# The last four steps written out and the first steps rearranged in a software-pipelined attention and channel-mix layer

## The chip, the cores and the metric

The kernel runs on one NeuronCore of a Trainium2 chip. Its engines are TensorE (PE), VectorE (DVE), ScalarE (ACT), GpSimd (POOL) and SyncE (SP), which here only issues DMAs. The metric is the device time of one execution in microseconds. Three timed runs of the kernel before gave 675.87, 676.71 and 678.83 us; the median is 676.71 us.

## The reference

Everything is float32; x is 4 x 2048 x 256 (batch, sequence, width). Cut to what matters:

```python
def proj(W, b):                                   # (n, heads, s, 16)
    return (einsum('nse,fe->nsf', x, W) + b).reshape(n, s, 16, 16).transpose(0, 2, 1, 3)
Q, K, V = proj(Wq, bq), proj(Wk, bk), proj(Wv, bv)
scores = einsum('nqhd,nkhd->nhqk', Q, K) / 4      # q, k run over the heads, h over the tokens
attn = softmax(scores, axis=-1)                   # a 16 x 16 matrix for each token
out = einsum('nhql,nlhd->nqhd', attn, V).reshape(n, s, e)
x = layernorm(x + einsum('nse,fe->nsf', out, Wo) + bo)
x_prev = x one row earlier, zero in a batch's first row
xr, xk = mu_r*x + (1 - mu_r)*x_prev, mu_k*x + (1 - mu_k)*x_prev
y = layernorm(x + sigmoid(xr @ W_r.T) * (square(relu(xk @ W_k.T)) @ W_v.T))
```

The attention of one token is among its 16 heads. The reshape of `out` hands the 16 heads of 16 neighbouring tokens to 16 rows that lie 128 apart.

## The kernel before

The 8192 tokens are cut into 32 slices of 256, 8 to a batch. A software pipeline runs over steps t from -2 to 35. In step t each engine works on several slices at once: slice p = t+2 is projected (`query`, `key`, `value`); slice r = t+1 has its scores computed a first time to find the row maxima (`score_rows`, `maximum`, `turn_maxima`, `take_maxima`); slice c = t has them computed transposed with the maxima folded in (`score_columns`, `exp`), is weighed with V (`weigh`) and divided by the sums (`take_attention`); slice o = t-1 goes through the output projection and the first layer norm (`turn_attention`, `take_attention_t`, `project_o`, `take_o`, `scales`, `norm1`), and its result is transposed one step later (`turn_x1`, `take_x1_t`); position n = t-3 of the list FEED is fed to the channel mix (`carry`, `differ`, `mix`, `feed_key`, `take_kk`, `square`, `feed_gate`, `take_r`, `feed_value`, `take_vv`, `scales`, `norm2`, `store_y`). FEED gives the first slice of each batch last.

The order of work is that of the code. Every engine has one queue, in which its instructions stand in program order, and every cross-engine dependence is a semaphore wait at the head of a helper. All data DMAs that repeat are issued by SP, in one queue: in a step it issues the load of x, the rows for the residual, four DMAs that spread the projected queries over partitions (`spread(p, 0)`), one store of y, four for the keys (`spread(p, 1)`), eight that gather V back from a DRAM copy (`load_v`), two that put the maxima into the query tile (`spread_maxima`), and one that stores V to DRAM (`store_v`). SP waits at each of them for its semaphore before it goes on.

PSUM has eight banks: `s_ps` takes four, for the scores and then the weighed values, and `bank_a` (query, value, feed key), `bank_b` (key, feed gate, feed value), `bank_c` (all work of slice o) and `bank_d` (transposed maxima) take one each. `score_rows(r)` overwrites `s_ps` and so waits for `take_attention(c)`. A matmul of 128x128 by 128x256 appears as two MATMUL records in the trace, so a projection of four calls is a group of eight records.

In the first steps most of the stages have nothing to do yet, and in steps 31 to 35 slices run out: step 31 attends slice 31, step 32 projects its output, step 33 transposes it, and the channel mix of positions 28 to 31 stands in steps 31 to 34, with a first layer norm still between them. The places that matter are PE's loop (L387 to L426), with `query` at L280, `value` and `project_o` at L272, scores at L322, the weighing at L350; SP's loop (L246 to L263), with `load_v` at L193 and `spread_maxima` at L220; DVE's `maximum` at L537 and `take_attention` at L544 and L548; ACT's `take_maxima` at L441 and `norm1` at L457; POOL's `square` at L680.

Of the kernel before, what the change touches and what calls it, by code (L numbers as in the profile page):

```python
# [5 lines left out]
ALU = mybir.AluOpType  # L6
# [30 lines left out]
LAST = SLICES + 4  # L37
# [14 lines left out]
def build(nc, x_tok, x_t, wqk_t, wv_t, wo_t, wr_t, wkk_t, wvv_t, b_qk, bv, bo, mu_r, mu_k, out):  # L52
    v_dram = nc.dram_tensor("v_dram", [SLICES, P, 2, E], F32).ap()

    with ExitStack() as ctx:
# [65 lines left out]
        s_ps = ps("s_ps", TILES)  # L121
        bank_a, bank_b, bank_c, bank_d = ps("bank_a"), ps("bank_b"), ps("bank_c"), ps("bank_d")
# [53 lines left out]
        def _(sp):  # L176
# [7 lines left out]
            def load_v(a):  # L184
                if a >= 2:
                    sp.wait_ge(weighed, a - 1)
                if a < 2:
                    sp.wait_ge(cleared, a + 1)
                sp.wait_ge(v_stored, (a + 1) * DMA)
                for t in range(TOK):  # L190
                    side, own = divmod(t, TOK_SIDE)
                    first = own * GROUPS + side * HALF
                    sp.dma_start(vp[a % 2][t * HEADS:(t + 1) * HEADS, :, :, side * WIDE:side * WIDE + D].rearrange("h u b d -> h (u b) d"),  # L193
                                 v_dram[a][first:first + HALF, :, :].rearrange("u b (h d) -> h (u b) d", d=D)
                                 ).then_inc(v_loaded[a % 2], DMA)
# [50 lines left out]
            for t in range(-2, LAST):  # L246
# [15 lines left out]
                if p < SLICES:  # L262
                    store_v(p)  # L263
            for i in range(2):
                sp.wait_ge(y_stored[i], DMA * SLICES // 2)

        @block.tensor
        def _(pe):
# [91 lines left out]
            def project_o(a):  # L360
                pe.wait_ge(at_taken, a + 1)
                rows_by(bank_c, attn_t, "wo", o_ready)
# [26 lines left out]
            for t in range(-2, LAST):  # L389
# [5 lines left out]
                if projects:  # L395
                    query(p)
                if finishes:
# [25 lines left out]
                if ranks:  # L423
                    turn_maxima(r)
                if feeds:
                    feed_value(n, 1)  # L426

        @block.scalar
        def _(act):
# [19 lines left out]
            def take_attention_t(a):  # L449
                act.wait_ge(at_ready, a + 1)  # L450
                act.wait_ge(o_ready, a)
                nc.scalar.activation(flat(attn_t), bank_c[:, :], ACT.Copy).then_inc(at_taken, 1)  # L452
# [40 lines left out]
            for t in range(-2, LAST):  # L493
# [5 lines left out]
                if projects:  # L499
                    take_projection(p, 0, bank_a, q_ready, q_taken)  # L500
                if finishes:
# [12 lines left out]
                if ranks:  # L514
                    take_maxima(r)

        @block.vector
        def _(dve):
# [39 lines left out]
            def take_o(a):  # L558
# [3 lines left out]
                nc.vector.tensor_tensor(flat(z), bank_c[:, :], flat(xb), ALU.add).then_inc(z_ready, 1)  # L562
# [4 lines left out]
            def mix(n):  # L567
                dve.wait_ge(diff_ready, n + 1)
                dve.wait_ge(kk_ready, n)
                dve.wait_ge(r_ready, n)  # L570
                x1t = x1t_of(FEED[n])
                for i, dst in ((1, xk), (0, xr)):
                    for ch in range(ECH):
                        for e in range(2):
                            own = slice(e, 2 * TOK, 2)
                            nc.vector.scalar_tensor_tensor(  # L576
# [160 lines left out]
```

## Time and profile before

| | us |
|---|---|
| median of three timed runs | 676.71 |
| the profiled execution's own time | 680.84 |
| its span (first to last instruction) | 679.0 |
| PE busy | 619.6 (91%) |
| DVE busy | 394.5 (58%) |
| ACT busy | 262.6 (39%) |
| POOL busy | 213.2 (31%) |

The page splits the span into 40 slices of 17 us and gives each one digit for the busy tenths of an engine (9 is 90% or more); PEclk is the clock that the chip granted to TensorE, in tenths of full speed.

```profile
PE   4687799999999999999999999999999999997753
...
PEclk9997999999999999999999999999999999999878
```

PE is filled from the sixth slice to the thirty-sixth. It is not in the first five, some 85 us, and in the last four.

### The profile page before, as it was taken

The numbers are of one execution on the slowest core, as the hardware profiler recorded it, in microseconds if no ns is written. First come the engines' busy times: TensorE is split into PE (matmuls) and PEld (weight loads), VectorE is DVE, ScalarE is ACT, GpSimd is POOL, SyncE is SP. The second block draws the span as 40 slices with busy tenths as digits, with TensorE's granted clock in tenths as the row PEclk, the third lists the DMA queues.
The fourth block names the chain that finished last, engine by engine and source line by source line (L and its number), as shares of the span: only waits on it lengthen the run. The fifth ranks groups of instructions, "written<-read, shape, count | busy, mean of one in ns | idle before, by whom it ended". The sixth has DMA issues, their size and how long they took to land.

```text
span 679.0 us, 28394 instructions
## 1 busy us (share of the span) xinstructions
PE 619.6 (91%) x12320; PEld 528.6 (78%) x12320; DVE 394.5 (58%) x816; ACT 262.6 (39%) x482; POOL 213.2 (31%) x395
## 2 busy tenths in 40 slices
PE   4687799999999999999999999999999999997753
PEld 3566678888888888888888788888888888876542
DVE  3434347666666666776665556766656666675441
ACT  1122344443344444434433344444434444433211
POOL 0001123333332333233333243333333233334331
PEclk9997999999999999999999999999999999999878
DMA  8543434444444545444454444444544455432001
GB/s 232 125 100 62 97 89 102 88 108 105 101 89 91 111 107 111 106 93 99 109 108 85 81 105 108 108 87 106 107 98 90 92 111 111 90 69 41 15 16 31
DMA packets 199579, 64.24 MB, mean 95 GB/s; under 512 B 144160, under 2 KB 186656, under 8 KB 199456
## 3 DMA queue, kind: packets, MB, share of 16 engines
q1 hardware_dynamic: 199136, 61.39, 42.3%
q8 instruction: 97, 1.59, 1.0%
q10 hardware_dynamic: 320, 1.05, 0.6%
q14 instruction: 26, 0.21, 0.1%
HBM read 27.27 MB, written 16.78 MB: 65 GB/s over the span
## 4 chain that ended last, share of the span: by engine, by line
PE 86%; issue 4%; SPq 3%; DVE 2%; DMA 2%; ACT 1%; POOL 1%; ACTq 0%; POOLq 0%
PE bank_a L280 17%; PE bank_b L272 16%; PE s_ps L322 14%; PE s_ps L350 9%; PE bank_b L280 9%; PE bank_a L272 9%; PE bank_c L272 7%; PE bank_c L293 4%; SPq L193 1%; SPq L213 1%; DMA bv_row<-bv 1%; ACT probs L446 1%; PE bank_d L336 1%; DMA qp<-max_t 1%; DVE xk L576 0%
## 5 line engine op out<-in xcount | busy, mean ns | idle before, releaser
L537 DVE TENSOR_REDUCE maxima<-s_ps 128x32 f32<-128x2048 f32 x32 | 73.3, 2292 | 126.2 <-PE s_ps L322 126.2
L652 POOL TENSOR_SCALAR var_eps<-mean_var 128x2 f32<-128x2 f32 x64 | 18.0, 281 | 195.5 <-issue 191.8
L446 ACT ACTIVATE probs<-s_ps 128x2048 f32<-128x2048 f32 x32 | 60.2, 1882 | 35.7 <-PE s_ps L322 35.7
L280 PE MATMUL bank_a<-xk,wkk_sb 128*128 128x256 f32 x256 | 67.0, 407 | 7.1 <-DVE xk L576 7.1
L280 PE MATMUL bank_a<-xt,wqk_by_parity 128*128 128x256 f32 x256 | 63.3, 391 | 10.1 <-DVE b_col L609 8.3
L350 PEld LDWEIGHTS s_ps<-vp,probs 128*64 128x64 f32 x2048 | 62.5, 138 | 11.3 <-issue 11.0
L272 PE MATMUL bank_b<-wvv_sb,k_act 128*128 128x256 f32 x256 | 65.6, 388 | 5.2 <-POOL k_act L680 2.9
L272 PE MATMUL bank_a<-wv_sb,xt 128*128 128x256 f32 x256 | 66.3, 404 | 2.3 <-issue 2.3
L457 ACT ACTIVATE x<-z,shift,rstd 128x256 f32<-128x256 f32 x56 | 30.5, 593 | 97.0 <-POOL shift L657 97.0
L350 PE MATMUL s_ps<-vp,probs 128*64 128x34 f32 x2048 | 66.3, 225 | 0.4
L280 PE MATMUL bank_b<-xt,wqk_by_parity 128*128 128x256 f32 x256 | 65.0, 397 | 0.5 <-issue 0.5
L322 PE MATMUL s_ps<-qp,kp 32*64 32x64 f32 x4096 | 52.8, 233 | 10.8 <-DMA qp<-max_t 5.8
L322 PEld LDWEIGHTS s_ps<-kp,qp 32*64 32x64 f32 x4096 | 47.7, 130 | 18.2 <-issue 18.2
L272 PE MATMUL bank_b<-wr_sb,xr 128*128 128x256 f32 x256 | 61.6, 384 | 0.0
L272 PE MATMUL bank_c<-wo_sb,attn_t 128*128 128x256 f32 x256 | 60.8, 380 | 0.7 <-ACT attn_t L452 0.7
L322 PEld LDWEIGHTS s_ps<-qp,kp 32*64 32x64 f32 x4096 | 47.8, 132 | 17.0 <-issue 10.1
L280 PEld LDWEIGHTS bank_a<-xt,wqk_by_parity 128*128 128x128 f32 x256 | 47.6, 196 | 16.5 <-issue 11.1
L280 PEld LDWEIGHTS bank_a<-xk,wkk_sb 128*128 128x128 f32 x256 | 48.2, 198 | 14.8 <-DVE xk L576 7.7
L322 PE MATMUL s_ps<-kp,qp 32*64 32x64 f32 x4096 | 52.7, 232 | 7.6 <-DVE attn L548 3.8
L441 ACT ACTIVATE max_t<-bank_d 32x128 f32<-32x128 f32 x32 | 8.5, 266 | 132.1 <-PE bank_d L336 132.1
L272 PEld LDWEIGHTS bank_b<-wvv_sb,k_act 128*128 128x128 f32 x256 | 47.1, 195 | 15.2 <-POOL k_act L680 5.6
L272 PEld LDWEIGHTS bank_a<-wv_sb,xt 128*128 128x128 f32 x256 | 47.7, 196 | 9.8 <-issue 2.1
(64 smaller groups left out, 938.3 us busy)
## 6 DMA issues: line engine op xcount, KB each, us to landing
xt<-x_t SPq DMA_DIRECT2D x32, 256.0 KB
q_raw<-full SPq DMA_DIRECT2D x128, 64.0 KB
k_raw<-full SPq DMA_DIRECT2D x128, 64.0 KB, 3.0
v_dram<-v_sb SPq DMA_DIRECT2D x32, 256.0 KB, 2.2
vp<-v_dram SPq DMA_DIRECT2D x256, 32.0 KB, 2.7
xrow<-x_tok SPq DMA_DIRECT2D x32, 256.0 KB
y_out<-y SPq DMA_DIRECT2D x32, 256.0 KB
qp<-max_t SPq DMA_DIRECT2D x64, 8.0 KB
```

What stands on the lines that cost most here:

```text
L193: sp.dma_start(vp[a % 2][t * HEADS:(t + 1) * HEADS, :, :, side * WIDE:side * WIDE + D].rearrange("h u b d -> h (u b) d"), v_dram[a][first: ...
L213: sp.dma_start(raw[j][a % 2][i * ROWS:(i + 1) * ROWS:2, :, :, :].rearrange("d h g t -> d (h g t)"), full[j][:, i, :, :, :].rearrange("p c ...
L272: mm = nc.tensor.matmul(dst[:, i * E:(i + 1) * E], lhs[:, c, i * P:(i + 1) * P], w[name][:, c, :], start=(c == 0), stop=(c == ECH - 1))
L280: mm = nc.tensor.matmul(dst[:, f * SLICE:(f + 1) * SLICE], cols_of(c, f), rhs[:, c, :], start=(c == 0), stop=(c == ECH - 1))
L293: mm = nc.tensor.transpose(dst[:, ch * SLICE + t * P:ch * SLICE + (t + 1) * P], src[:, t, ch * P:(ch + 1) * P], ident[:, :])
L322: mm = nc.tensor.matmul(s_ps[side * SIDE:(side + 1) * SIDE, first:first + SIDE], group_of(stationary, a, i, g, b), group_of(moving, a, i, ...
L350: mm = nc.tensor.matmul(s_ps[b * SIDE:(b + 1) * SIDE, first:first + SIDES * WIDE], probs[:, u % TILES, u // TILES * 2 + b, :], vp[a % 2][: ...
L441: nc.scalar.activation(max_t[:, :], bank_d[0:GROUPS, 0:P], ACT.Copy).then_inc(mt_taken, 1)
L446: nc.scalar.activation(probs[:, :, :, :].rearrange("p i g n -> p (i g n)"), s_ps[:, :], ACT.Exp).then_inc(exp_done, 1)
L457: nc.scalar.activation(x1_of(a)[:, e, :], z[:, e, :], ACT.Identity, bias=shift[:, e:e + 1], scale=rstd[:, e:e + 1]).then_inc(x1_ready, 1)
L537: nc.vector.tensor_reduce(maxima[:, :, :], s_ps[:, :].rearrange("p (i g n) -> p i g n", i=TILES, g=IN_TILE), AX.X, ALU.max).then_inc(max_d ...
L652: nc.gpsimd.tensor_scalar(ve[:, :], mv[:, :, 1], EPS, None, ALU.add).then_inc(ready, 1)
```

## The change

Two stretches of the program are reordered; no arithmetic is added or removed.

**The end.** The loops now stop after step 30, and what steps 31 to 35 did is written out in one sequence per engine. Slice 31's attention is transposed into the first bank of `s_ps` and projected into the second (`s_first`, `s_second`), so that it needs no wait for `bank_c`; both come in right after `feed_key(28)`, and the transpose of slice 30's result comes between them. `mix` is split in `mix_key` and `mix_gate`. DVE takes slice 31's output before it mixes for position 29, and mixes for a position before it finishes the one before it (`take_vv`). POOL computes the first layer norm's scales for slice 31 ahead of the squaring for position 29, and the difference for position 31 ahead of the squaring for position 30. SP issues the rows of slice 31 and then the five last stores of y.

**The beginning.** SP loads x for slice 1 ahead of the value weights and bias. In steps -2 to 2, SP stores V before it gathers, and gathers V in two halves of four DMAs, with `spread_maxima` between them; in step -1 the keys' spread and the store of V come after all that. In steps 0 to 2, PE runs `value` right after `weigh` and ahead of `score_rows`, DVE takes it ahead of `maximum`, and the transpose of the maxima moves from the end of the step to the next one, behind its `query`; ACT's copy of the maxima moves the same way, behind its copy of the queries.

SP in step -1, from the load of x for slice 2 to the gather of V for slice 0, before:

```order
L181 DMA xt<-x_t 128x2x256
L213 DMA q_raw<-full 16x8x128 x4
L213 DMA k_raw<-full 16x8x128 x4
L193 DMA vp<-v_dram 16x32x16 x8
L220 DMA qp<-max_t 4x8x64 x2
```

and of the change:

```order
L182 DMA xt<-x_t 128x2x256
L214 DMA q_raw<-full 16x8x128 x4
L194 DMA vp<-v_dram 16x32x16 x4
L221 DMA qp<-max_t 4x8x64 x2
L194 DMA vp<-v_dram 16x32x16 x4
L214 DMA k_raw<-full 16x8x128 x4
```

The spread of the keys has gone from ahead of the gather of V (`vp`) to behind it, and the maxima (`qp<-max_t`) stand after four of the eight gathers.

PE from the weighing of slice 1 in step 1 to the transposed scores of slice 2 in step 2, before:

```order
L350 MATMUL s_ps<-vp,probs 64x34 x32
L322 MATMUL s_ps<-kp,qp 64x64 x64
L272 MATMUL bank_a<-wv_sb,xt 128x256 x4
L336 MATMUL bank_d<-ident,maxima 32x128
L293 MATMUL bank_c<-ident,x_held 128x128 x4
L280 MATMUL bank_a<-xt,wqk_by_parity 128x256 x4
L293 MATMUL bank_c<-ident,attn 128x128 x4
L322 MATMUL s_ps<-qp,kp 64x64 x64
```

and of the change:

```order
L366 MATMUL s_ps<-vp,probs 64x34 x32
L288 MATMUL bank_a<-wv_sb,xt 128x256 x4
L338 MATMUL s_ps<-kp,qp 64x64 x64
L309 MATMUL bank_c<-ident,x_held 128x128 x4
L296 MATMUL bank_a<-xt,wqk_by_parity 128x256 x4
L352 MATMUL bank_d<-ident,maxima 32x128
L309 MATMUL bank_c<-ident,attn 128x128 x4
L338 MATMUL s_ps<-qp,kp 64x64 x64
```

The value projection (`bank_a<-wv_sb,xt`) has moved ahead of the scores for the maxima (`s_ps<-kp,qp`), and the maxima's transpose (`bank_d<-ident,maxima`) behind the next query projection.

PE from the feed of position 28 (`bank_a<-xk`, feed key) to that of position 30, before:

```order
L280 MATMUL bank_a<-xk,wkk_sb 128x256 x4
L272 MATMUL bank_b<-wr_sb,xr 128x256 x4
L272 MATMUL bank_b<-wvv_sb,k_act 128x256 x4
L293 MATMUL bank_c<-ident,x_0 128x128 x4
L293 MATMUL bank_c<-ident,attn 128x128 x4
L272 MATMUL bank_c<-wo_sb,attn_t 128x256 x4
L280 MATMUL bank_a<-xk,wkk_sb 128x256 x4
L272 MATMUL bank_b<-wr_sb,xr 128x256 x4
L272 MATMUL bank_b<-wvv_sb,k_act 128x256 x4
L293 MATMUL bank_c<-ident,x_1 128x128 x4
L280 MATMUL bank_a<-xk,wkk_sb 128x256 x4
```

and of the change:

```order
L296 MATMUL bank_a<-xk,wkk_sb 128x256 x4
L309 MATMUL s_ps<-ident,attn 128x128 x4
L309 MATMUL bank_c<-ident,x_0 128x128 x4
L288 MATMUL s_ps<-wo_sb,attn_t 128x256 x4
L288 MATMUL bank_b<-wr_sb,xr 128x256 x4
L288 MATMUL bank_b<-wvv_sb,k_act 128x256 x4
L296 MATMUL bank_a<-xk,wkk_sb 128x256 x4
L309 MATMUL bank_c<-ident,x_1 128x128 x4
L288 MATMUL bank_b<-wr_sb,xr 128x256 x4
L288 MATMUL bank_b<-wvv_sb,k_act 128x256 x4
L296 MATMUL bank_a<-xk,wkk_sb 128x256 x4
```

The transpose and projection of slice 31's attention (now in `s_ps`) stand behind the feed key of position 28 and no longer behind its feed value, and the transpose of its result (`x_1`) stands inside the feed of position 29.

The diff, cut to its core:

```diff
-LAST = SLICES + 4
+FULL = SLICES - 1
...
+        s_first, s_second = s_ps[:, 0:512], s_ps[:, 512:1024]
...
-            def load_v(a):
+            def load_v(a, sides=range(SIDES)):
...
+            load_x(1)
             load_w("wv", wv_loaded)
             sp.dma_start(bv_row[:, :], bv.rearrange("(o f) -> o f", o=1).broadcast_to([P, E])).then_inc(wv_loaded, DMA)
-            load_x(1)
...
-            for t in range(-2, LAST):
+            for t in range(-2, FULL):
...
                 if p < SLICES:
                     spread(p, 0, q_taken)
+                if t < 3:
+                    if t != -1:
+                        spread(p, 1, k_taken)
+                        store_v(p)
+                    if 0 <= r:
+                        load_v(t + 1, (0,))
+                        spread_maxima(r)
+                        load_v(t + 1, (1,))
+                    if t == -1:
+                        spread(p, 1, k_taken)
+                        store_v(p)
+                    continue
...
+            load_rows(SLICES - 1)
+            for n in range(SLICES - 5, SLICES):
+                store_y(n)
...
-            def turn_attention(a):
+            def turn_attention(a, bank=bank_c):
                 pe.wait_ge(attn_done, a + 1)
-                pe.wait_ge(xt_taken, 2 * a)
-                to_columns(bank_c, attn[a % 2][:, :, :].rearrange("p (e u) d -> p e (u d)", e=2), at_ready)
+                if bank is bank_c:
+                    pe.wait_ge(xt_taken, 2 * a)
+                to_columns(bank, attn[a % 2][:, :, :].rearrange("p (e u) d -> p e (u d)", e=2), at_ready)
...
+                if 1 <= t <= 3:
+                    turn_maxima(c)
                 if finishes:
...
                     weigh(c)
+                if p == 0:
+                    pe.wait_ge(wv_loaded, N_WV_DMAS * DMA)
+                if 0 <= t < 3:
+                    value(p)
...
-                if projects:
-                    if p == 0:
-                        pe.wait_ge(wv_loaded, N_WV_DMAS * DMA)
+                if projects and not 0 <= t < 3:
                     value(p)
                 if feeds:
                     feed_value(n, 0)
-                if ranks:
+                if ranks and not 0 <= t < 3:
                     turn_maxima(r)
                 if feeds:
                     feed_value(n, 1)
+            a, n = SLICES - 1, SLICES - 4
+            turn_x1(a - 2)
+            turn_attention(a - 1)
+            score_columns(a)
+            project_o(a - 1)
+            weigh(a)
+            feed_key(n)
+            turn_attention(a, s_first)
+            turn_x1(a - 1)
+            project_o(a, s_second)
+            feed_gate(n)
+            feed_value(n, 0)
+            feed_value(n, 1)
+            feed_key(n + 1)
+            turn_x1(a)
+            feed_gate(n + 1)
+            feed_value(n + 1, 0)
+            feed_value(n + 1, 1)
+            for m in (n + 2, n + 3):
+                feed_key(m)
+                feed_gate(m)
+                feed_value(m, 0)
+                feed_value(m, 1)
...
+            a, n = SLICES - 1, SLICES - 4
+            take_x1_t(a - 2)
+            take_attention_t(a - 1)
+            exp(a)
+            norm2(n - 1)
+            norm1(a - 1)
+            take_attention_t(a, s_first)
+            take_kk(n)
+            take_x1_t(a - 1)
+            take_r(n)
+            norm1(a)
+            take_kk(n + 1)
...
+                if 0 <= t < 3:
+                    take_v(p)
                 if ranks:
                     maximum(r)
-                if projects:
+                if projects and not 0 <= t < 3:
                     take_v(p)
+            a, n = SLICES - 1, SLICES - 4
+            take_vv(n - 1)
+            mix_key(n)
+            mix_gate(n)
+            take_o(a - 1)
+            take_attention(a)
+            take_o(a, s_second)
+            mix_key(n + 1)
+            mix_gate(n + 1)
+            take_vv(n)
...
+            add_bias(a)
+            square(n)
+            carry(a - 1)
+            differ(n + 1)
+            scales(mean_var, var_eps, rstd, shift, ln1_step, ln1_ready, x1_ready, a)
+            square(n + 1)
...
```

## Rows read from the trace of the kernel before

**Rows 1.** Page, part 4: shares of the chain that ended last, by engine.

```profile
PE 86%; issue 4%; SPq 3%; DVE 2%; DMA 2%; ACT 1%; POOL 1%; ACTq 0%; POOLq 0%
```

**Rows 2.** Timeline, PE, filling: start us, length, line, op, [idle before <-releaser].

```profile
16.65 1.97 PE L280 MATMUL bank_a<-xt,wqk_by_parity 128*128 128x256 f32 x8 [0.94 <-DVE v_sb L523]
...
32.34 2.10 PE L322 MATMUL s_ps<-qp,kp 32*64 32x64 f32 x128 [4.73 <-DMA qp<-max_t]
...
34.37 2.90 PE L280 MATMUL bank_b<-xt,wqk_by_parity 128*128 128x256 f32 x8
...
48.77 1.81 PE L322 MATMUL s_ps<-qp,kp 32*64 32x64 f32 x128 [1.10 <-DMA qp<-max_t]
...
52.34 1.89 PE L272 MATMUL bank_c<-wo_sb,attn_t 128*128 128x256 f32 x8
...
54.16 2.06 PE L350 MATMUL s_ps<-vp,probs 128*64 128x34 f32 x64
...
57.50 1.43 PE L322 MATMUL s_ps<-kp,qp 32*64 32x64 f32 x110 [1.28 <-DVE attn L548]
...
61.14 0.68 PE L322 MATMUL s_ps<-kp,qp 32*64 32x64 f32 x18 [2.21 <-issue]
...
61.76 3.78 PE L272 MATMUL bank_a<-wv_sb,xt 128*128 128x256 f32 x8
...
69.00 1.14 PE L322 MATMUL s_ps<-qp,kp 32*64 32x64 f32 x82
...
71.68 0.75 PE L322 MATMUL s_ps<-qp,kp 32*64 32x64 f32 x46 [1.53 <-issue]
...
83.18 2.79 PE L272 MATMUL bank_a<-wv_sb,xt 128*128 128x256 f32 x8 [2.25 <-issue]
...
89.47 1.29 PE L322 MATMUL s_ps<-qp,kp 32*64 32x64 f32 x101
```

**Rows 3.** Timeline, SP's DMA issues in the filling, same columns.

```profile
22.05 3.32 SPq L213 DMA_DIRECT2D k_raw<-full  x4
...
25.50 4.21 SPq L193 DMA_DIRECT2D vp<-v_dram  x8
...
29.75 1.30 SPq L220 DMA_DIRECT2D qp<-max_t  x2
```

**Rows 4.** Timeline, DVE and ACT, filling: first row maxima, first copy of maxima.

```profile
22.60 2.29 DVE L537 TENSOR_REDUCE maxima<-s_ps 128x32 f32<-128x2048 f32 x1 [1.89 <-PE s_ps L322]
...
25.27 0.27 ACT L441 ACTIVATE max_t<-bank_d 32x128 f32<-32x128 f32 x1 [4.05 <-PE bank_d L336]
```

**Rows 5.** Page, part 6: DMA issues, KB each, median us to landing.

```profile
vp<-v_dram SPq DMA_DIRECT2D x256, 32.0 KB, 2.7
```

**Rows 6.** Timeline, PE, the last five steps, same columns.

```profile
623.36 1.99 PE L280 MATMUL bank_a<-xk,wkk_sb 128*128 128x256 f32 x8
...
627.86 1.96 PE L272 MATMUL bank_b<-wvv_sb,k_act 128*128 128x256 f32 x8 [0.78 <-ACT gate_tanh L476]
...
629.66 0.60 PE L293 MATMUL bank_c<-ident,x 128*128 128x128 f32 x4
...
640.78 3.47 PE L272 MATMUL bank_b<-wvv_sb,k_act 128*128 128x256 f32 x8 [2.88 <-POOL k_act L680]
...
648.10 3.78 PE L280 MATMUL bank_a<-xk,wkk_sb 128*128 128x256 f32 x8 [3.42 <-DVE xk L576]
...
667.18 1.97 PE L272 MATMUL bank_b<-wvv_sb,k_act 128*128 128x256 f32 x8 [0.78 <-ACT gate_tanh L476]
```

**Rows 7.** Timeline, ACT and POOL, the last steps: norm1(30) and one squaring.

```profile
624.80 1.09 ACT L457 ACTIVATE x<-z,shift,rstd 128x256 f32<-128x256 f32 x2 [2.60 <-POOL shift L657]
...
639.69 1.04 POOL L680 TENSOR_TENSOR k_act<-k_relu 128x512 f32<-128x512 f32 x1 [1.68 <-ACT k_relu L471]
```

**Rows 8.** Windows of 10 us: busy us (instructions) per engine, granted PE clock, DMA.

```profile
630.00:640.00 10.00, 6.33 (x31) 4.92 (x29) 6.04 (x19) 4.34 (x9) 4.63 (x11) 1.00 0.11 26
640.00:650.00 10.00, 5.80 (x17) 4.57 (x18) 4.66 (x14) 1.89 (x5) 3.69 (x7) 0.69 0.00 1
```

More of the change, by code:

```diff
@@ L189, in load_v @@
                 sp.wait_ge(v_stored, (a + 1) * DMA)
[L190 to L195, printed above, removed]
+                for side in sides:
+                    for own in range(TOK_SIDE):
+                        t, first = side * TOK_SIDE + own, own * GROUPS + side * HALF
+                        sp.dma_start(vp[a % 2][t * HEADS:(t + 1) * HEADS, :, :, side * WIDE:side * WIDE + D].rearrange("h u b d -> h (u b) d"),
+                                     v_dram[a][first:first + HALF, :, :].rearrange("u b (h d) -> h (u b) d", d=D)
+                                     ).then_inc(v_loaded[a % 2], DMA)
             def load_rows(a):
@@ L388, in _ @@
             pe.wait_ge(scaled, 5)
-            for t in range(-2, LAST):
+            for t in range(-2, FULL):
                 p, r, c, o, n = t + 2, t + 1, t, t - 1, t - 3
@@ L492, in _ @@
             act.wait_ge(scaled, 5)
-            for t in range(-2, LAST):
+            for t in range(-2, FULL):
                 p, r, c, o, n = t + 2, t + 1, t, t - 1, t - 3
@@ L513, in _ @@
                     take_r(n)
-                if ranks:
+                if ranks and not 0 <= t < 3:
                     take_maxima(r)
+            a, n = SLICES - 1, SLICES - 4
[10 more added lines that the diff above has]
+            take_kk(n + 1)
+            take_x1_t(a)
+            take_r(n + 1)
+            norm2(n)
+            take_kk(n + 2)
+            take_r(n + 2)
+            norm2(n + 1)
+            take_kk(n + 3)
+            take_r(n + 3)
+            norm2(n + 2)
+            norm2(n + 3)
         @block.vector
@@ L565, in take_o, with mix, mix_key, mix_gate @@
                 moments(z, stats, mean_var, ln1_step, a)
-            def mix(n):
+            def mix(n, i, dst):
+                x1t = x1t_of(FEED[n])
+                for ch in range(ECH):
+                    for e in range(2):
+                        own = slice(e, 2 * TOK, 2)
+                        nc.vector.scalar_tensor_tensor(
+                            out=dst[:, ch, e * P:(e + 1) * P].rearrange("p (t h) -> p h t", t=TOK), in0=diff[:, ch, :, own],
+                            scalar=mu[:, i, ch:ch + 1], in1=x1t[:, ch, :, own], op0=ALU.mult, op1=ALU.add
+                        ).then_inc(mix_ready, 1)
+            def mix_key(n):
                 dve.wait_ge(diff_ready, n + 1)
                 dve.wait_ge(kk_ready, n)
+                mix(n, 1, xk)
+            def mix_gate(n):
                 dve.wait_ge(r_ready, n)
[L571 to L576, printed above, removed]
-                                out=dst[:, ch, e * P:(e + 1) * P].rearrange("p (t h) -> p h t", t=TOK), in0=diff[:, ch, :, own],
-                                scalar=mu[:, i, ch:ch + 1], in1=x1t[:, ch, :, own], op0=ALU.mult, op1=ALU.add
-                            ).then_inc(mix_ready, 1)
+                mix(n, 0, xr)
             def take_vv(n):
@@ L616, in _ @@
             dve.wait_ge(wv_loaded, N_WV_DMAS * DMA)
-            for t in range(-2, LAST):
+            for t in range(-2, FULL):
                 p, r, c, o, n = t + 2, t + 1, t, t - 1, t - 3
@@ L623, in _ @@
                 if feeds:
-                    mix(n)
+                    mix_key(n)
+                    mix_gate(n)
                 if ranks:
@@ L688, in _ @@
                 pool.wait_ge(identities, n + 1)
-            for t in range(-2, LAST):
+            for t in range(-2, FULL):
                 p, r, c, o, n = t + 2, t + 1, t, t - 1, t - 3
@@ L706, in _ @@
                     add_bias(c)
+            a, n = SLICES - 1, SLICES - 4
+            carry(a - 2)
+            differ(n)
+            scales(mean_var2, var_eps2, rstd2, shift2, ln2_step, ln2_ready, y_ready, n - 1)
+            scales(mean_var, var_eps, rstd, shift, ln1_step, ln1_ready, x1_ready, a - 1)
+            add_bias(a)
[4 more added lines that the diff above has]
+            square(n + 1)
+            carry(a)
+            differ(n + 2)
+            scales(mean_var2, var_eps2, rstd2, shift2, ln2_step, ln2_ready, y_ready, n)
+            differ(n + 3)
+            square(n + 2)
+            scales(mean_var2, var_eps2, rstd2, shift2, ln2_step, ln2_ready, y_ready, n + 1)
+            square(n + 3)
+            scales(mean_var2, var_eps2, rstd2, shift2, ln2_step, ln2_ready, y_ready, n + 2)
+            scales(mean_var2, var_eps2, rstd2, shift2, ln2_step, ln2_ready, y_ready, n + 3)
 def kernel(L0_attn_x, L0_attn_Wq, L0_attn_bq, L0_attn_Wk, L0_attn_bk, L0_attn_Wv, L0_attn_bv, L0_attn_Wo, L0_attn_bo,
```

23 lines of the change are left out of this document (17 added, 6 removed).

## The prediction

> **What bounds the kernel now.** I read the page's shares of the chain first: PE is on 86% of it, and no other engine or queue has more than 4% [rows 1]. Between the two ends the page shows PE busy at 9 tenths or more in every slice and the change moves nothing, so only the ends can pay. Then I read PE's own order of time there, and looked up on the other engines what ended each gap.
>
> In the filling the gaps come from the loop through the maxima: scores, row maxima (2.29 us), transpose and copy, SP's two DMAs, landing, transposed scores. In step -1 PE waits 4.73 us for the maxima [rows 2], and SP is the cause: they were copied at 25.54 (25.27 + 0.27) [rows 4], but SP was still busy with the keys' spread until 25.37 and with eight gathers of V (4.21 us), so they went out at 29.75 and the scores started at 32.34, 2.59 later [rows 2, 3]. PE also waits 1.28 us for `take_attention` behind each weighing, and three gaps of 2.21, 1.53 and 2.25 us have no releaser ("issue") [rows 2].
>
> At the end PE waits for one position of FEED at a time: 0.78 us for the gate, 2.88 us for a squaring, 3.42 us for a mix, and the groups behind such a gap take 3.47 to 3.78 us where 1.96 to 1.99 is usual [rows 6]. The granted clock is 1.00 from 630 to 640 and 0.69 from 640 to 650 [rows 8]: part of that stretch is at 1.2 GHz, where all before was at 2.4.
>
> **The end, step by step.** Nothing changes until `feed_key(28)` ends at 625.35 (623.36 + 1.99) [rows 6]; the last matmul of before ends at 669.15 (667.18 + 1.97) [rows 6]. That is 43.8 us. Of the change, PE has in this stretch
> - 12 groups of eight (one `project_o`, three `feed_key`, four `feed_gate`, four `feed_value`). Start to start such a group takes 1.82 (52.34 to 54.16) [rows 2]: 21.8;
> - 3 transposes of four, 0.60 long and some 0.45 start to start [rows 6]: 1.4;
> - 4 waits of 0.78 for `take_r` between gate and value [rows 6]: 3.1, since in all four the order is still gate, copy, value;
> - the copy of slice 31's transposed attention ahead of `project_o`, mostly beside the transpose of slice 30: 0.2, and 0.3 for where the last pieces end.
>
> Sum 26.8, so PE ends at 652.2 and saves 17.0. What stands behind it (last gated product, statistics, scales, norm, store) is the same 9.85 us as before (679.0 - 669.15).
>
> Each wait that is gone has a successor that must be early enough. `turn_x1(30)` needs `norm1(30)`, done at 625.89 (624.80 + 1.09) [rows 7]; PE gets there at 625.9 behind the transpose of slice 31: 0.1 at most. The squaring, which cost 2.88 since POOL did slice 31's scales first and ACT `norm1(31)` ahead of its copy, now follows `take_kk` at once and is done some 1.8 us (the copy, at most 0.78, and 1.04 [rows 7]) after `feed_key`, before the gate and its wait (1.82 + 0.78). `mix_key(29)` comes behind `take_o(31)` on DVE, near 631.4, and PE wants it at 633. `mix_key(30)` needs `carry` and `differ` behind the squaring, near 639.0; PE wants it at 639.7. That is the tightest, 0.7 us. `mix_key(31)` is near 643.7, wanted at 646. If the 0.7 is gone, a mishap costs what it overruns, 1 us or so, and no more.
>
> The Trainium skill ("TensorE: Matmul & The Clock Gate", section "A second HAM failure mode: psum-queue depth-cycling") warns that short idle spells between groups of matmuls that go round PSUM banks make the clock swing between its levels. The new end is like that, a 0.78 gap every 6 us. The stretch from 623 to 640 has just such gaps and was granted 1.00 in the window that I can read [rows 8]; so the rule does not enter the sum, and stands below as a rival.
>
> **The filling, step by step.**
> - Loading x for slice 1 ahead of the value weights: `query(1)` waits for `v_sb` (0.94), not for x [rows 2], so it gains nothing. The value weights and bias land up to 1 us later; PE has some slack before `score_rows(0)`. I take 0, bounds 0 and +0.4.
> - Step -1: SP has four gathers (half of 4.21) from 22.05 to 24.2, then waits for the copy at 25.54. With the same 2.59 the transposed scores start at 28.2 instead of 32.34: -4.1.
> - Step 0: the keys' spread is now behind the gathers. SP ends the second half at 29.0, the spread at 31.5, and it lands at about 33.8; DVE regroups and then takes the attention until 36.0. `weigh(0)` runs near 31.8 (V's second half lands at 29.0 + 2.7 = 31.7 [rows 5]), `value(2)` fills PE until 35.6, and the scores for the maxima start at 36.1, end at 37.7. SP must in that time issue two spreads, a store, a load, the rows and four gathers: free at 41.0, with the copy ready at 40.8. So the next transposed scores are at 43.6, before 48.77 [rows 2]: -5.2.
> - Steps 1 and 2, from one start of the transposed scores to the next: 1.6 scores, 1.8 key, 1.8 `project_o`, 2.0 weigh, 1.8 value, 1.6 scores, then 5.8 round the maxima (0.1 + 2.29 + 0.65 + 2.59 [rows 3, 4] and 0.2 behind the queries' copy) = 16.4. Before, 20.2 (48.77 to 69.00) and 20.5 (69.00 to 89.47) [rows 2]. But these hold the three gaps "issue" (6.0 us) and groups at the low clock (`value` 3.78 and 2.79, +1.9 and +0.9) [rows 2]. Without them before would be near 16 too: moving `value` up covers the 1.28 wait, but takes 1.8 of work from under the maxima's loop, where PE now idles 3 us or more. So the rearranged order by itself is worth nothing in these steps, and what counts is how much of stalls and low clock comes back. None: 3.8 + 4.0 more saved, -13.0 in all. All three stalls, and 1.5 of low clock behind each of the three idle spells (2.10 for the scores and 2.90 for the key in place of 1.6 and 1.9, as at 32.34 [rows 2]): the steps take 20.1 and 21.7, and 1.5 more is lost after them, -2.5 in all.
>
> No row shows the stalls in the new order; they lie in dense runs of short matmuls, of which the change has as many. I take the end nearer to the rows of before, with part of the low clock avoided: -5.7. Bounds -13 and -2.5.
>
> On the stalls the Trainium skill ("Runtime: NRT & Kernel Launch", section "Instruction fetch mechanics") says that an engine streams its program in blocks and that crossing a block boundary is mostly hidden. If instruction fetch is what these gaps are, the trace does not bear the rule out here: 6.0 us in 25 us stood open. By the rule alone the filling would come to the -13 end.
>
> **Sum.** -17.0 - 5.7 = -22.7. The profiled execution itself took 680.84 against the median of 676.71; both terms are differences, so I take them from the median: 654.0 us (the profiled execution would be about 658).
>
> **Rivals.**
> 1. The filling keeps almost nothing, end as forecast: 676.7 - 17.0 - 1.5 = 658 to 660. For it: the idle spells of 3 us in three steps running, as the one of 4.73 that was followed by a slow key [rows 2]. Against: the 4.1 of step -1 come from SP's queue, whatever the clock does.
> 2. The filling keeps all: 676.7 - 17.0 - 12 = 647.7. For it: the stalls do not recur in most of the run. Against: three in a row in the same kind of code.
> 3. The end loses a part: the clock falls once in it, and three groups take 3.5, +5: 659. For it: what a gap of 2.88 did at 640 [rows 6]; against: no gap over 0.8 is left.
> 4. Slower than before: the low level all through. If PE is at 1.2 GHz in the whole written-out end, its 12 groups cost 1.7 more each (3.5 against 1.8 [rows 6]) and the transposes 1, so the stretch takes 48.2 instead of 43.8, +4.4; in the filling four more groups at 3.5 turn -2.5 into +4.3: 685. It decides from ten of the twelve slow groups on, where the end's gain is gone. The psum rule above would have it so; the window from 630 to 640 speaks against it.
>
> **How the numbers follow.** Forecast 654.0: 0.55, with its own range 651 to 657.5. Rival 1: 0.17. Rival 2: 0.14. Rival 3: 0.11. Rival 4: 0.02, and 0.01 for a mishap that brings no change. The range takes the forecast and most of rivals 1 to 3: 648 to 660. A measurement of this kernel can tell about 0.5% (3.4 us) from no change; all cases but the last two are faster by more: 0.97, 0.01, 0.02.
>
> **What would show it.** In the changed profile: transposed scores of slice 0 near 28 and of slice 1 near 44; SP idle ahead of the first maxima; PE's idle ahead of the transposed scores 3 us or more in steps 1 to 3; the transposed scores of slice 3 between 77 and 87; groups of 1.8 throughout the end with gaps of 0.8 after each gate only; PE's last matmul about 27 us after `feed_key(28)`, and 9.9 us behind it. A gap ahead of `feed_key(30)`, or a granted clock under 0.95 in the last 40 us of PE, would make the end's term wrong; transposed scores of slice 3 later than 87 the filling's.

## The result

| | us |
|---|---|
| before, median of 4 | 677.77 (675.87 to 681.05) |
| changed, median of 4 | 660.57 (659.04 to 662.27) |
| ratio | 0.9742, 95% interval 0.9691 to 0.9793 |
| profiled execution, changed | 661.84, span 659.8 |

The change takes 17.2 us off, where 22.7 was forecast, and the time lies 0.6 us outside the range of 648 to 660. The kernel before stood at 677.77 by then, 1.1 above the 676.71 from which the forecast was taken. Here and below a ratio is close to that of the means with the slowest runs of the kernel before left out, and so not always that of the two medians shown. The page of the changed kernel, its engine rows and the shares of the chain (before: [rows 1]):

```profile
PE   4868889999999999999999989999999999999883
...
PEclk9988889999999999999999999999999999999998
...
PE 89%; issue 3%; DMA 2%; SPq 2%; DVE 1%; ACT 1%; POOL 0%; ACTq 0%; POOLq 0%; DVEq 0%
```

The last four slices of PE have gone from 7 7 5 3 to 9 8 8 3, and the clock no longer falls before the last one. The first four read 4 8 6 8 and are as uneven as before, and the clock reads 8 in four slices there, from 33 to 99 us, where before it read 7 in one.

**The end.** Timeline of PE, changed kernel (start us, length, line, op, [idle before <-releaser]); it answers to [rows 6]:

```profile
621.26 1.99 PE L296 MATMUL bank_a<-xk,wkk_sb 128*128 128x256 f32 x8
623.09 0.60 PE L309 MATMUL s_ps<-ident,attn 128*128 128x128 f32 x4
623.84 0.66 PE L309 MATMUL bank_c<-ident,x 128*128 128x128 f32 x4 [0.15 <-ACT x L501]
624.38 1.99 PE L288 MATMUL s_ps<-wo_sb,attn_t 128*128 128x256 f32 x8
...
628.87 1.97 PE L288 MATMUL bank_b<-wvv_sb,k_act 128*128 128x256 f32 x8 [0.78 <-ACT gate_tanh L520]
...
647.90 1.97 PE L288 MATMUL bank_b<-wvv_sb,k_act 128*128 128x256 f32 x8 [0.78 <-ACT gate_tanh L520]
```

The transpose and projection of slice 31 stand right behind the feed key of position 28, every group of eight takes 1.89 to 1.99, and of the gaps only those of 0.78 ahead of the four feed values remain, and one of 0.15. From the end of `feed_key(28)` (623.25) to the last matmul's (649.87) it is 26.6 us, where before it was 43.8 and the forecast 26.8.

**The filling.** The same view of the first steps, to be read beside [rows 2]:

```profile
28.82 1.59 PE L338 MATMUL s_ps<-qp,kp 32*64 32x64 f32 x128 [0.46 <-DMA qp<-max_t]
...
38.85 1.90 PE L338 MATMUL s_ps<-kp,qp 32*64 32x64 f32 x128 [2.39 <-DVE attn L616]
40.69 3.19 PE L296 MATMUL bank_a<-xt,wqk_by_parity 128*128 128x256 f32 x8
...
47.35 2.27 PE L338 MATMUL s_ps<-qp,kp 32*64 32x64 f32 x128 [2.93 <-DMA qp<-max_t]
49.55 3.78 PE L296 MATMUL bank_b<-xt,wqk_by_parity 128*128 128x256 f32 x8
...
66.36 1.97 PE L338 MATMUL s_ps<-qp,kp 32*64 32x64 f32 x128 [2.67 <-DMA qp<-max_t]
68.26 3.06 PE L296 MATMUL bank_b<-xt,wqk_by_parity 128*128 128x256 f32 x8
...
85.78 1.59 PE L338 MATMUL s_ps<-qp,kp 32*64 32x64 f32 x128 [2.70 <-DMA qp<-max_t]
...
94.64 1.99 PE L296 MATMUL bank_a<-xk,wkk_sb 128*128 128x256 f32 x8
```

The transposed scores start at 28.82, 47.35, 66.36 and 85.78 for slices 0 to 3, against 32.34, 48.77, 69.00 and 89.47: 3.5 us are won in step -1, and 1.4 are left of them a step later. Behind each of the idle spells of 2.7 to 2.9 us a group takes 3.06 to 3.78. In this pair of executions the feed key of position 0 comes 3.05 us earlier (94.64 against 97.69); how little that means is what the experiments show.

SP's queue in the same stretch, from the second half of V's gather for slice 0 to the maxima of slice 1 (it answers to [rows 3]):

```profile
27.72 1.96 SPq L194 DMA_DIRECT2D vp<-v_dram  x4
29.73 3.80 SPq L214 DMA_DIRECT2D k_raw<-full  x4
33.57 0.59 SPq L226 DMA_DIRECT2D v_dram<-v_sb  x1
34.20 1.29 SPq L182 DMA_DIRECT2D xt<-x_t  x1
...
38.93 3.07 SPq L214 DMA_DIRECT2D k_raw<-full  x4
...
42.73 2.03 SPq L194 DMA_DIRECT2D vp<-v_dram  x4
44.92 1.23 SPq L221 DMA_DIRECT2D qp<-max_t  x2
```

From 27.72 to 46.15 SP has no rest of 0.2 us or more. The keys' spread takes 3.80 us for four DMAs and the load of x 1.29. The maxima go out at 44.92, and two things were ready only just before that: SP, which issued the last of the four gathers until 44.76, and the maxima's own copy by ACT, which ended at 44.89. The chain of work in order of time (start us, length, what) names what PE waited for at 38.85:

```profile
32.93 3.39 DMA k_raw<-full
...
36.35 0.04 DVE kp L599
...
37.30 0.42 DVE wvv_sb L704
```

The keys landed 3.39 us after their last issue began, DVE regrouped them and still had the halving of the feed's value weights (0.42) ahead of the attention. So in this execution the late keys made PE's scores, its query and the copy of the maxima late, just when SP's own queue came free; which of the two sets the time, numbers 2 and 5 tell.

### The profile page after: what moved, and what is told of

It reads as the page before. It is cut to its first block, busy times and chain, and to the rows that moved or that the text cites. A ratio compares the mean times of both kernels' runs of the same rounds, so it can differ in the third digit from the quotient of the medians.

```text
span 659.8 us, 28397 instructions
## 1 busy us (share of the span) xinstructions
PE 615.1 (93%) x12320; PEld 525.5 (80%) x12320; DVE 394.7 (60%) x816; ACT 262.1 (40%) x482; POOL 212.1 (32%) x395
## 4 chain that ended last, share of the span: by engine, by line
PE 89%; issue 3%; DMA 2%; SPq 2%; DVE 1%; ACT 1%; POOL 0%; ACTq 0%; POOLq 0%; DVEq 0%
PE bank_a L296 17%; PE bank_b L288 17%; PE s_ps L338 15%; PE bank_b L296 10%; PE s_ps L366 9%; PE bank_a L288 8%; PE bank_c L288 8%; PE bank_c L309 4%; DMA bv_row<-bv 1%; DMA qp<-max_t 1%; DVE maxima L605 1%; PE bank_d L352 1%; DMA k_raw<-full 1%; SPq L214 0%; SPq L221 0%
## 5 line engine op out<-in xcount | busy, mean ns | idle before, releaser
L296 PE MATMUL bank_b<-xt,wqk_by_parity 128*128 128x256 f32 x256 | 69.1, 416 | 0.7 <-issue 0.7
L288 PE MATMUL bank_b<-wvv_sb,k_act 128*128 128x256 f32 x256 | 64.1, 381 | 3.2 <-ACT gate_tanh L520 3.1
L288 PE MATMUL bank_a<-wv_sb,xt 128*128 128x256 f32 x256 | 63.7, 392 | 0.0
L296 PE MATMUL bank_a<-xk,wkk_sb 128*128 128x256 f32 x256 | 63.5, 391 | 0.0
L630 DVE TENSOR_TENSOR z<-bank_c,xb 128x512 f32<-128x512 f32 x31 | 21.4, 691 | 59.4 <-PE bank_c L288 59.4
L296 PEld LDWEIGHTS bank_b<-xt,wqk_by_parity 128*128 128x128 f32 x256 | 49.2, 202 | 9.5 <-issue 1.1
L288 PEld LDWEIGHTS bank_c<-wo_sb,attn_t 128*128 128x128 f32 x248 | 48.2, 195 | 7.2
```

The costliest lines, as they stand in the source:

```text
L288: mm = nc.tensor.matmul(dst[:, i * E:(i + 1) * E], lhs[:, c, i * P:(i + 1) * P], w[name][:, c, :], start=(c == 0), stop=(c == ECH - 1))
L296: mm = nc.tensor.matmul(dst[:, f * SLICE:(f + 1) * SLICE], cols_of(c, f), rhs[:, c, :], start=(c == 0), stop=(c == ECH - 1))
L630: nc.vector.tensor_tensor(flat(z), bank[:, 0:2 * E], flat(xb), ALU.add).then_inc(z_ready, 1)
```

## The experiments

Each kernel was timed beside the kernel before on the same chip (numbers 1 to 4 on one chip, 5 to 8 on a second, 9 to 11 on a third); the median and the ratio to the kernel before are given, with its 95% interval, then one execution's trace. "Filler" is matmuls whose results nobody reads.

**1. The end alone.** The changed kernel with the filling of before (order of SP, PE, ACT and DVE, and the load of x; where the conditions are negated, the test is dropped).

```diff
-                if t < 3:          # SP
+                if False:
-                if 1 <= t <= 3:    # PE, ACT
+                if False:
-                if 0 <= t < 3:     # PE, DVE
+                if False:
```

> The written-out end with the filling steps as they were. Theory A (the end carries all of the gain, the rearranged filling is worth about nothing): ratio to the kernel before 0.974, about 660 us, the same as the full change. Theory B (the filling is worth the 3 us by which the two profiles differ at feed_key(0), 97.69 against 94.64): about 663, and 2 to 4 us slower than the full change. Both expect PE's last matmul 26.6 us after feed_key(28) ends.

660.21 us, ratio 0.9758 (0.9706 to 0.9810): the full change's time without its filling, theory A. PE in the filling:

```profile
50.29 1.73 PE L338 MATMUL s_ps<-qp,kp 32*64 32x64 f32 x128 [0.70 <-DMA qp<-max_t]
...
66.13 1.14 PE L338 MATMUL s_ps<-qp,kp 32*64 32x64 f32 x82
68.01 0.75 PE L338 MATMUL s_ps<-qp,kp 32*64 32x64 f32 x46 [0.75 <-issue]
...
79.54 3.44 PE L288 MATMUL bank_a<-wv_sb,xt 128*128 128x256 f32 x8 [1.75 <-issue]
...
94.72 1.99 PE L296 MATMUL bank_a<-xk,wkk_sb 128*128 128x256 f32 x8
```

In the old order this execution brings the feed key of position 0 at 94.72, not at 97.69. Its step from 50.29 to 66.13 has no gap without a releaser and no slow group and takes 15.8 us, the next one with 0.75 and 1.75 us of gaps and a slow `value` 20.1.

**2. The filling alone.** The changed kernel with `FULL = SLICES + 4` and the written-out sequences deleted.

> The rearranged filling with the old last five steps. Theory A: ratio 1.00, within 1 us of the kernel before. Theory B: 3 us faster, 0.9955. My prediction had it 5.7 us faster, 0.9915.

676.62 us, ratio 1.0001 (0.9969 to 1.0033). The rearranged filling is worth 0, and by the interval at most 2.2 us either way. Theory A holds.

Its trace also tells what holds the maxima of slice 1 (PE, ACT's copy of the maxima, SP):

```profile
47.20 2.27 PE L335 MATMUL s_ps<-qp,kp 32*64 32x64 f32 x128 [5.14 <-DMA qp<-max_t]
43.19 0.25 ACT L459 ACTIVATE max_t<-bank_d 32x128 f32<-32x128 f32 x1
44.77 1.21 SPq L221 DMA_DIRECT2D qp<-max_t  x2
```

Here PE's scores and query were earlier and at full clock, and the copy was done at 43.44, 1.45 us sooner than in the changed kernel's trace; the maxima still left only at 44.77, when SP had issued all that stood ahead of them, and PE idled 5.14 us. So SP's queue is enough to keep the transposed scores of slice 1 at 47.2.

**3. PE kept busy in the filling.** The changed kernel with filler in PE's idle spells of the first steps.

```diff
+            def keep_busy(calls):
+                for _ in range(calls):
+                    nc.tensor.matmul(bank_b[:, 0:E], wqk_by_parity[:, 0, 0, 0, :], w["wqk"][:, 0, 0:E], start=True, stop=True)
...
                 if attends:
+                    if 1 <= t <= 3:
+                        pe.wait_ge(k_taken, 2 * p)
+                        keep_busy(6)
                     score_columns(c)
...
+                if t == 0:
+                    pe.wait_ge(k_taken, 2 * (p + 1))
+                    keep_busy(2)
                 if ranks:
                     score_rows(r)
```

> The full change with matmuls of no use in PE's idle spells of the filling: six calls of 128x256 ahead of the transposed scores in steps 1 to 3, two ahead of the scores for the maxima in step 0. Theory A (half of what the filling's order wins is given back by matmuls at the low clock behind these spells): query, scores and key behind the spells go from 3.2, 2.3 and 3.8 us to 1.9, 1.6 and 2.0, and feed_key(0) starts 4 to 6 us earlier than 94.64. Theory B (the loop through the maxima sets the pace and a faster PE only waits longer): less than 1.5 us.

654.23 us, ratio 0.9659 (0.9616 to 0.9703): by the medians 6.3 us faster than the full change, by the ratios 5.6; against numbers 1 and 4, on the same chip, 6.0 and 7.0. PE, first the filler, then the real work:

```profile
43.23 2.76 PE L406 MATMUL bank_b<-wqk_sb,wqk_by_parity 128*128 128x256 f32 x12
46.47 1.59 PE L338 MATMUL s_ps<-qp,kp 32*64 32x64 f32 x128 [0.48 <-DMA qp<-max_t]
47.99 1.99 PE L296 MATMUL bank_b<-xt,wqk_by_parity 128*128 128x256 f32 x8
...
62.96 1.59 PE L338 MATMUL s_ps<-qp,kp 32*64 32x64 f32 x128
...
79.42 1.59 PE L338 MATMUL s_ps<-qp,kp 32*64 32x64 f32 x128
...
86.58 1.99 PE L296 MATMUL bank_a<-xk,wkk_sb 128*128 128x256 f32 x8
```

The window from 40 to 50 us of this kernel and of the changed kernel (busy us and instructions per engine, then granted clock and DMA; [rows 8] has the columns):

```profile
40.00:50.00 10.00, 8.89 (x163) 7.31 (x163) 4.22 (x3) 3.58 (x5) 1.27 (x1) 1.00 0.56 105
```

```profile
40.00:50.00 10.00, 7.07 (x192) 5.98 (x179) 4.20 (x3) 1.80 (x5) 1.26 (x1) 0.67 0.53 95
```

With the filler the granted clock is 1.00 in every window from 30 us on, the key behind the scores takes 1.99 instead of 3.78, and both full steps take 16.5 us (46.47, 62.96, 79.42), the 16.4 that the prediction worked out for the new order. The feed key of position 0 comes at 86.58, 8 us earlier than in the changed kernel's trace: theory A, and more than the 4 to 6 us that it had. Start to start, the transposed scores and the key behind the waits take 3.35 here (46.47 to 49.82) and 5.77, 4.80 and 4.94 in the changed kernel's steps 1 to 3.

**4. The keys' spread first in step -1.** In SP's block for the first steps `spread(p, 1, k_taken)` stands first for every t, and `store_v(p)` last in step -1.

> The full change, but in step -1 SP issues the keys' spread ahead of the gathers of V, as in all other steps. Theory A (the spread, issued at 29.73 to 33.53 and landed at 36.35, makes DVE regroup late and PE wait 2.39 us for take_attention; this was the step that the prediction had at 33.8): maxima go out about 1 us later (27.4), the transposed scores of slice 0 start near 29.9, the spread lands before 29, the 2.39 us wait goes down to about 0.3, weighing waits for V instead, and the scores of slice 1 start 1 to 2 us earlier than 38.85. Theory B (V's gather is as late as the keys): they start at 38.8 again.

661.19 us, ratio 0.9762 (0.9702 to 0.9822), the full change's within the noise.

PE:

```profile
31.42 2.26 PE L337 MATMUL s_ps<-qp,kp 32*64 32x64 f32 x128 [2.96 <-DMA qp<-max_t]
...
39.96 1.65 PE L337 MATMUL s_ps<-kp,qp 32*64 32x64 f32 x128
...
47.06 1.74 PE L337 MATMUL s_ps<-qp,kp 32*64 32x64 f32 x128 [2.23 <-DMA qp<-max_t]
```

The wait for `take_attention` is gone, but the scores of slice 1 start at 39.96, not 1 to 2 us earlier than 38.85: the maxima left 2.6 us later (28.91), and PE, behind a wait of 2.96, ran the transposed scores (2.26) and the key (2.51) slowly and began the weighing at 36.05 instead of 32.48. Theory A has the wait right and the start wrong; theory B has the start nearer, by another cause than its own. The next transposed scores are at 47.06, as in the changed kernel (47.35), and once more SP's gathers (until 44.43) and the copy (until 44.59) were done together, so this run does not say which of them holds the maxima.

**5. ACT issues the keys' spread of steps -1 to 2.**

```diff
                 if projects:
                     take_projection(p, 1, bank_b, k_ready, k_taken)
+                    if -1 <= t < 3:
+                        spread_keys(p)       # the four DMAs of spread(p, 1), issued by ACT
```

SP keeps only the keys' spread of step -2.

> The full change with the keys' spread of steps -1 to 2 issued by ACT behind its own copy, in place of SP. Theory A (in step 0 SP's queue sets the time of the maxima: from 27.72 to 44.92 it is never free, and one spread took 3.80 us where I had 2.5): SP is free 3 us earlier there, the wait for take_attention in step 0 (2.39) goes, the transposed scores of slice 1 start at 43 to 44.5 and not at 47.35, and feed_key(0) comes 3 us earlier, about 91.5, unless the clock takes a part. Median 658. Theory B (the DMA engines, not the issuing, are the limit there): the maxima land at 47 again.

659.68 us, ratio 0.9721 (0.9683 to 0.9759).

PE:

```profile
44.22 1.59 PE L338 MATMUL s_ps<-qp,kp 32*64 32x64 f32 x128 [2.22 <-DMA qp<-max_t]
...
61.07 2.26 PE L338 MATMUL s_ps<-qp,kp 32*64 32x64 f32 x128 [3.06 <-DMA qp<-max_t]
63.26 3.78 PE L296 MATMUL bank_b<-xt,wqk_by_parity 128*128 128x256 f32 x8
```

The transposed scores of slice 1 start at 44.22, 3.1 us earlier, at full clock, as theory A had it. With number 2 this shows that SP's issuing was the limit there. With SP relieved, the copy (41.48 to 41.75) comes after SP's gathers (41.30) and is the next limit. The feed key of position 0 comes at 91.28. But the median gains 0.9 us, less than its noise, where 2.6 was expected, and in this execution the next two transposed scores and keys run slow (2.26 and 3.78) behind 3.06 and 2.66 us of idle time.

**6 to 8 and 10. Which order, once the clock is kept.** Number 6 is number 1 with ten calls of filler ahead of the transposed scores in step 0 and two in steps 1 to 3. Number 7 is the changed kernel with SP's halves but the old order on PE, ACT and DVE, the store of V last, and two calls ahead of the transposed scores. Number 8 is number 3 with number 5's edit, number 10 is number 7 with it.

> The written-out end with the old filling, and matmuls of no use ahead of the transposed scores: ten calls in step 0, two in steps 1 to 3. Theory A (the old and the new order cost the same because the new one leaves longer idle spells to the low clock and the old one a late first step): it keeps the clock at 1.00 from 30 us on, the key behind the first transposed scores goes from 3.06 to 2.0 us, and the gain over the old filling is 2 to 4 us (one or two spells where the other kernel has three or four), so about 657, short of the 654.2 of the new order kept busy. Theory B (any kernel kept busy comes to the same): 654.

658.75 us, ratio 0.9711 (0.9675 to 0.9748).

> The full change with SP's halves kept, but PE, ACT and DVE in the old order of the filling (value behind the scores, maxima transposed at once), the store of V behind the gathers, and two calls of no use ahead of the transposed scores of steps 1 to 3. Theory A (at full clock the old order of PE has steps of 15.8 us, as 50.29 to 66.13 in the run with the old filling, the new one 16.5, as 46.47 to 62.96 in the run kept busy): steps 1 and 2 take 15.8 to 16.0 each, and it is 1 us faster to 1 us slower than 654.2, the slower if short spells still lower the clock or fetch stalls come back. Theory B (moving value ahead of the scores is what keeps PE even): 3 us slower than 654.2.

653.63 us, ratio 0.9622 (0.9580 to 0.9665). Feed key of position 0 at 89.47, with a 4.44 us wait for `take_attention` in step 0. The median is where theory A had it, but steps 1 and 2 take 17.4 and 17.3 us and not 15.8 to 16.0: behind each 1.28 us wait for `take_attention` the scores take 2.10 and 2.25 and the value projection 2.76 and 2.53. The clock is not kept throughout in this kernel (granted 0.83 from 50 to 60 and from 70 to 80).

> The kept-busy kernel of 654.2 us with ACT issuing the keys' spread of steps -1 to 2. If SP's queue is what sets step 0: transposed scores of slice 1 near 43.5 against 46.47, the six calls of no use end before the maxima land, and the median is 651 to 652. If the DMA engines are: 654 again.

654.03 us, ratio 0.9647 (0.9609 to 0.9685), the median of the second case. In the profiled execution (648.78, the fastest of seven) the transposed scores of slice 1 start at 45.56, where 43.5 was expected, since the copy that releases SP's maxima ended only at 42.8 and the filler lasted until 45.6.

> The kept-busy kernel in the old order of PE, with ACT issuing the keys' spread of steps -1 to 2. With SP relieved, the 4.44 us wait for take_attention in step 0 goes (the keys land by 29) and PE needs no filler there: scores of slice 1 near 35.5 against 38.60, feed_key(0) near 86 against 89.47. Theory A (steps of 15.8 us at full clock are the best of all orders): median 650 to 652. Theory B (the median follows the trace of one run only loosely, as the four kept-busy kernels lay between 653.6 and 658.8): 653 to 654.

653.90 us, ratio 0.9633 (0.9581 to 0.9685), theory B. Its PE in step 0 shows why one trace tells little of such a kernel:

```profile
36.53 1.16 PE L335 MATMUL s_ps<-kp,qp 32*64 32x64 f32 x87 [1.27 <-DVE attn L630]
41.05 1.01 PE L335 MATMUL s_ps<-kp,qp 32*64 32x64 f32 x41 [3.37 <-issue]
42.00 3.78 PE L285 MATMUL bank_a<-wv_sb,xt 128*128 128x256 f32 x8
```

PE stood 3.37 us in the middle of a run of scores with no releaser, and the value projection behind it ran at the low clock; the other kept-busy traces have no such gap there. Its feed key of position 0 comes at 90.74, not near 86. Numbers 3, 7, 8 and 10 cannot be told apart; all beat the full change by 6.3 us and more by the medians, 5.6 and more by the ratios. Number 6 is nearer its theory A and gains only 1.5 over number 1 (3 by the ratios, on another chip): the fillers of the old order left its waits for `take_attention` open and a slow stretch from 41 to 47.

**9. The old end kept busy.** The kernel before with six filler calls into `s_ps` ahead of the feed value of position 29 and seven ahead of the feed keys of positions 30 and 31.

> The kernel before, unchanged in order, with matmuls of no use in the three long idle spells of its end: six calls ahead of the feed value of position 29 and seven ahead of the feed keys of positions 30 and 31. It parts what the written-out end won into waits and clock. Theory A (of the 17 us about 6 are clock: 3.47, 3.78, 3.06 and 3.52 us for groups that take 1.9 otherwise, the rest are waits that the new order covers): ratio 0.991, 671 to 673 us. Theory B (the clock is a small part, since DVE, POOL and ACT set the pace between the groups): within 2 us of the kernel before.

673.92 us, ratio 0.9933 (0.9899 to 0.9967), 4.6 us by the ratio, with 2.3 either way: theory A.

PE at the end:

```profile
623.40 1.99 PE L280 MATMUL bank_a<-xk,wkk_sb 128*128 128x256 f32 x8
...
640.83 1.99 PE L272 MATMUL bank_b<-wvv_sb,k_act 128*128 128x256 f32 x8 [0.30 <-POOL k_act L688]
...
646.68 1.99 PE L280 MATMUL bank_a<-xk,wkk_sb 128*128 128x256 f32 x8 [0.40 <-DVE xk L584]
...
661.33 1.97 PE L272 MATMUL bank_b<-wvv_sb,k_act 128*128 128x256 f32 x8 [0.78 <-ACT gate_tanh L484]
```

The window from 640 to 650 is granted 1.00 (0.69 in [rows 8]), the groups that took 3.47 and 3.78 take 1.99, and from the start of `feed_key(28)` to that of the last group it is 37.9 us instead of 43.8 and of 26.6 in the new order. So of the 17.2 us by which the end's stretch shrank in the traces, 5.9 go with the clock and the remaining 11.3 with the waits that the new order covers; each figure is from one trace.

**11. The full change again.**

> The full change once more, to have it on the same chip as the two others and to see how far its filling moves from run to run: ratio 0.974 again; feed_key(0) between 92 and 96; the end 26.6 us after feed_key(28) again.

664.00 us, ratio 0.9775 (0.9725 to 0.9825), where 0.974 was expected, which the interval holds. The feed key of position 0 comes at 97.42, outside what was expected; the end takes 26.6 us again.

## Why the prediction was right or wrong

**The end (-17.0): right.** 26.6 us measured against 26.8 worked out, four gaps of 0.78, no gap ahead of `feed_key(30)`, 9.9 us behind the last matmul. The clock held at 1.00 through gaps of 0.8, in all traces of the new end. So the rule that the prediction cites from the Trainium skill ("TensorE: Matmul & The Clock Gate", section "A second HAM failure mode: psum-queue depth-cycling") does not bite at this size of gap; the rival "slower" and the third one fall. The prediction read groups of 3.47 to 3.78 us behind all three kinds of gap; [rows 6] has them behind those of 2.88 and 3.42 alone, and 1.96 to 1.97 behind 0.78, as in the new end. The end measured alone (number 1) gives 16.4 us, with an interval of some 3.5 either way.

**The filling (-5.7): wrong, it is 0, within 2.2 us either way.** Number 2 measures it alone. This is the term of the sum that failed, and three steps of its working are at fault:

1. *"Free at 41.0"*, SP in step 0. I added up the shortest durations of each issue (a spread 2.5, a load 0.45). The first spread took 3.80, the load 1.29, the second 3.07, and the maxima went out at 44.92. My -5.2 at the start of slice 1's transposed scores was -1.4 in the trace. Number 2 shows them held by SP alone, and number 5 confirms it: with the keys' spreads off SP's queue they start 3.1 us earlier. The first keys' spread also ended at 33.53, not 31.5, and landed 2.8 us after that, not 2.3 (36.32 against 33.8), which gave the 2.39 us wait for `take_attention` and, with the slow query behind it, put the maxima's copy at 44.89, not 40.8.
2. *The low clock.* I priced it at 1.5 us a spell and took "part of it avoided". It was avoided nowhere: the query takes 3.19 behind the wait in step 0, the keys 3.78, 3.06 and 3.62 in steps 1 to 3. Scores and key together cost 5.5 us in steps 1 to 3 over what they take in number 3, where the -2.5 end of my range had 4.5. Number 3 shows that this is what the filling had to give, 6.3 us by the medians. That the new order leaves PE idle 3 us in each step, because `value` was taken from under the loop, was in the prediction, and its price too; the choice between the ends was too kind.
3. *The reference.* The sum was made against one execution of before, at 680.84 us 4.1 above its median, with the feed key of position 0 at 97.69, and the difference was then taken off the median. The same filling in numbers 1 and 9 has it at 94.72 and 96.10; the new one has it at 94.64, 93.19 (number 2) and 97.42 (number 11). The means, 96.2 and 95.1, are one microsecond apart, less than either varies. The gaps without a releaser that I counted (6.0 us) were in part that execution's: in number 1 the three that the working had are none, 0.75 and 1.75. Against the execution that I used, the changed trace is 3.05 us earlier, inside my -13 to -2.5, and my own sign of a wrong filling, transposed scores of slice 3 later than 87, did not show (85.78). A bound read from one execution could not see a term of 0.

The gaps without a releaser were fewer in the new order: from 50 us to the feed key there is one, of 1.19 to 1.44, in the changed trace and numbers 4, 5 and 11 and none in number 2, against 6.9 us in before, 3.7 in number 1 and 3.3 in number 9. That this saving went to the low clock is likely from the slow groups, but no run parts the two. In the changed kernel:

```profile
79.61 0.34 PE L338 MATMUL s_ps<-kp,qp 32*64 32x64 f32 x8 [1.19 <-issue]
```

The place of such a gap is not random. In all four of those traces it comes behind 120 of the 128 records of this same group, and in before and numbers 1 and 9, whose PE order up to here is the same, the last one comes behind 101 of the 128 of the transposed scores of slice 3. Only its length changes, or it stays away.

The first rival (the filling keeps almost nothing, 658 to 660, chance 0.17) is what happened, with a low clock behind idle spells as its argument said, and the range stopped where that rival did, with no room for how much the time of the kernel before itself varies. How near the range the time fell is little merit: by the ratio 0.9742 and the 676.71 of the forecast it would have been 659.3, inside it, and the filling's term would have been just as wrong. That the early load of x gains nothing is not contradicted: `query(1)` waits 0.94 us for `v_sb` in both orders.

What stays open is what these gaps are, and why they come in some executions and not in others.

## What to carry to other kernels

A reordering that removes a wait from one place and work from under another is worth only what the slowest resource allows; add up every issue of the DMA-issuing queue at the price that it has when the queue never rests (here up to 4.28 us for a spread that takes 2.5 at its shortest). Where PE idles about 3 us, the low clock behind the wait can cost another 1.5 to 2.4 us, as here, and filler wins that back for a few lines of code. In a stretch of unrepeated steps take several executions before a difference of 3 us is given a cause.

## What the runs showed that was not expected

Matmuls of no use cost nothing where PE waits: 20 calls more, and 6.3 us less by the medians (number 3). The stretch between the two ends, from the feed key of position 0 to that of position 28, takes 525.6 to 527.6 us in the changed kernel, in before and in numbers 1, 2, 4, 5 and 11, while the start of that stretch lies anywhere from 91.3 to 97.7: most of the spread between executions is made in the first 100 us. And four DMAs of 64 KB, issued back to back, kept SP from 2.47 us (the changed kernel, from 54.28) to 4.28 us (number 5, from 32.97).
